# Edge convolution: the next step's comparison arrays are made before VectorE waits for the turned sums

### What is the reference?

```python
edge_index = jnp.stack([src, dst])
xn = _layernorm(x, axis=-1)
...
msg = jax.nn.relu(x[src] + edge_attr @ We + be)        # x is xn here; edge_attr is 100000 x 64
aggr = jax.ops.segment_sum(msg, dst, num_segments=N)   # N = 6250
z = (1.0 + GINE_EPS) * x + aggr
h = jax.nn.relu(z @ W1 + b1) @ W2 + b2
```

### Which lines change?

VectorE's three comparisons become a function `compare`, called once for step 0 ahead of the loop and then, for step k + 1, within step k: after the two additions and the copy of column numbers, and ahead of the wait for the turned sums. The last pair of steps is taken out of the loop, since the last step has no successor. The other engines' programs stay as they are.

```diff
-                with dve.Fori(0, S1 // 2) as i:
+                def compare(k, q, n):
+
+                    dve.wait_ge(s_am[q], n + q)
+                    nc.vector.tensor_tensor(inwin[:, q, :, :], ps_io[0:W1E, None, :].broadcast_to([W1E, B, P]),
+                                            rel[:, bass.ds(k * B, B)][:, :, None].broadcast_to([W1E, B, P]), ALU.is_equal).then_inc(s_win[q], 1)
+
+                    dve.wait_ge(s_cnt[q], n)
+                    cols = bass.ds(k * CB, CB)
+                    nc.vector.tensor_tensor(hot_hi[:, q, :, :], ps_io[:, None, 0:NHI].broadcast_to([P, CB, NHI]),
+                                            M["hi"][:, cols][:, :, None].broadcast_to([P, CB, NHI]), ALU.is_equal).then_inc(s_hi, 1)
+                    nc.vector.tensor_tensor(hot_lo[:, q, :, :], ps_io[:, None, :].broadcast_to([P, CB, P]),
+                                            M["lo"][:, cols][:, :, None].broadcast_to([P, CB, P]), ALU.is_equal).then_inc(s_hot, 1)
+
+                def step(i, q, more):
+                    k = 2 * i + q
+                    for h in range(2):
+                        dve.wait_ge(s_e[q], i * 2 + (h + 1))
+                        dve.wait_ge(s_g[q][h], i * 64 + 64)
+                        nc.vector.tensor_tensor(msg[:, q, h * HB:(h + 1) * HB, :].rearrange("p b d -> p (b d)"), ps_e[h][:, :],
+                                                xg[:, q, h * HB:(h + 1) * HB, :].rearrange("p b d -> p (b d)"), ALU.add).then_inc(s_sum, 1)
+                    dve.wait_ge(s_sum, 2 * k + 2)
+                    stage_next(i, q)
+                    if more:
+                        compare(k + 1, 1 - q, i + q)
+                    dve.wait_ge(s_nt, k + 1)
+                    dve.wait_ge(s_agg, k)
+                    add_window(bass.ds(k, 1), 1 - q)
+                    if q == 0:
+                        nc.vector.bn_stats(...)
+
+                compare(0, 0, 0)
+                with dve.Fori(0, LASTI) as i:
                     for q in range(2):
-                        k = 2 * i + q
...
+                        step(i, q, True)
+                step(LASTI, 0, True)
+                step(LASTI, 1, False)
```

More of the change, by code:

```diff
@@ L569, in add_window @@
                     nc.vector.tensor_tensor(here, ps_a[:, q, D:2 * D].rearrange("p (c n) -> p c n", c=KD), here, ALU.add).then_inc(s_agg, 1)
-                with dve.Fori(0, S1 // 2) as i:
-                    for q in range(2):
-                        k = 2 * i + q
[L575 to L597, removed]
@@ new lines, in step @@
+                def step(i, q, more):
[13 more added lines that the diff above has]
+                    if q == 0:
+                        nc.vector.bn_stats(M["bst"][:, bass.ds(i, 1), :].rearrange("p t s -> p (t s)"),
+                                           M["xn"][:, bass.ds(i, 1), :].rearrange("p t d -> p (t d)")).then_inc(s_stat, 1)
```

### Where does the old version spend its time?

The page is one execution under the profiler, slowest core; times in us unless marked ns, Lnnn a source line. Parts: engine busy times, 40 slices in busy tenths (PEclk is TensorE's granted clock), DMA queues, the critical chain, the costliest instruction groups (busy, mean ns, idle before and its releaser), DMA issues. The chain is left out here.

```text
span 3425.5 us, 34900 instructions
## 1 busy us (share of the span) xinstructions
PE 2535.4 (74%) x10528; PEld 1874.3 (55%) x10528; DVE 1606.1 (47%) x3183; ACT 707.2 (21%) x1077; POOL 1714.9 (50%) x1732
## 2 busy tenths in 40 slices
PE   3788888888888887779999978599999997000008
PEld 2566666666666664556666655366666665000006
DVE  6455555555555557666678788200000010000894
ACT  1121222222222223322332322121111111000005
POOL 1556665666566640002221213377777777777521
PEclk8787887887788878989999999799999999555559
DMA  6533333333344433210000000422222222111536
GB/s 224 183 105 109 107 108 105 107 106 108 104 114 114 111 88 104 75 57 25 25 15 24 25 9 2 81 54 54 53 54 54 54 54 54 17 17 17 165 122 277
DMA packets 223186, 280.86 MB, mean 82 GB/s; under 512 B 95826, under 2 KB 174696, under 8 KB 222090
## 3 DMA queue, kind: packets, MB, share of 16 engines
q0 software_dynamic: 68416, 133.35, 16.5%
q1 hardware_dynamic: 113866, 108.62, 10.5%
q10 hardware_dynamic: 40832, 38.01, 3.5%
HBM read 215.36 MB, written 64.48 MB: 82 GB/s over the span
## 5 line engine op out<-in xcount | busy, mean ns | idle before, releaser
L421 POOL DMA_INDIRECT xg<-xn_dram,gidx x784 | 743.8, 949 | 443.0 <-issue 226.8
L1962 POOL DMA_INDIRECT er<-row_dram,gi x784 | 740.0, 944 | 258.3 <-issue 214.3
L456 PE MATMUL ps_e<-we,eaT 65*128 65x256 f32 x1568 | 487.5, 466 | 68.0 <-DVE arena L588 61.3
L473 PE MATMUL ps_a<-arena 128*128 128x256 f32 x1568 | 498.4, 475 | 13.1 <-ACT arena L506 13.1
L473 PEld LDWEIGHTS ps_a<-arena 128*128 128x128 f32 x1568 | 388.7, 248 | 95.0 <-ACT arena L506 12.1
L456 PEld LDWEIGHTS ps_e<-we,eaT 65*128 65x128 f32 x1568 | 345.8, 232 | 132.1 <-DVE arena L588 72.3
L2268 PE MATMUL ps_c<-eo,shift 128*128 128x256 f32 x294 | 69.3, 394 | 449.8 <-ACT shift L2232 446.1
L2013 PE MATMUL ps_em<-zT_all,ew 128*128 (+2 forms) x832 | 352.6, 578 | 37.2 <-DMA eb_r<-in_eb 24.3
L2095 DVE TENSOR_TENSOR eo<-ps_en,eb_r 128x1024 f32<-128x1024 f32 (+1 forms) x52 | 60.5, 1163 | 662.8 <-PE ps_en L2023 662.8
L2023 PE MATMUL ps_en<-ew,hid 128*128 128x256 f32 x1568 | 347.4, 380 | 2.1 <-ACT hid L2060 2.1
L2023 PEld LDWEIGHTS ps_en<-ew,hid 128*128 128x128 f32 x1568 | 298.5, 191 | 62.3 <-issue 22.5
(11 more groups left out here) (286 smaller groups left out, 2860.5 us busy)
## 6 DMA issues: line engine op xcount, KB each, us to landing
eaT<-in_eaT SPq DMA_DIRECT2D x98, 256.0 KB
eo_dram<-eo ACTq DMA_DIRECT2D x48, 512.0 KB, 3.0
eo<-eo_dram SPq DMA_DIRECT2D x8, 2048.0 KB
xg<-xn_dram,gidx POOLq DMA_INDIRECT x784, 2.8
er<-row_dram,gi POOLq DMA_INDIRECT x784
xm<-xm_dram SPq DMA_DIRECT2D x24, 512.0 KB, 4.3
erow<-arena ACTq DMA_DIRECT2D x1, 10240.0 KB
eo<-eo_dram SPq DMA_DIRECT2D x17, 512.0 KB
```

What stands on the lines that cost most here:

```text
L421: pool.indirect_dma_start(xg[:, q, b, :], None, M["xn_dram"], bass.IndirectOffsetOnAxis(ap=gidx[:, q, b:b + 1], axis=0)).then_inc(s_g[q][b ...
L456: t = pe.matmul(ps_e[h][:, b * D:(b + 1) * D], eaT[:, q, h * HB + b, :], we[:, :], start=True, stop=True)
L473: t = pe.matmul(ps_a[:, q, 0:D], inwin[:, q, b, :], msg[:, q, b, :], start=(b == 0), stop=(b == B - 1), skip_group_check=True)
L1962: pool.indirect_dma_start(er[:, r, b, :], None, M["row_dram"], bass.IndirectOffsetOnAxis(ap=gi[:, r, b:b + 1], axis=0)).then_inc(s_get[r], 16)
```

### How long did it take before?

| | |
|---|---|
| measured, median of 3 | 3439.91 us |
| profiled execution, its own time | 3427.2 us |
| profiled execution, span | 3425.5 us |
| edge convolution's loop, first comparison to last turned sums added | about 84 to 1286 us of the span |
| 700 to 900 us: busy TensorE / VectorE / ScalarE / GpSimd | 169.37 / 107.21 / 40.64 / 121.72 us of 200 |
| 700 to 900 us: mean granted TensorE clock | 0.79 of full |
| 618 to 622 us, inside one step: granted clock | 0.50 |
| 625.6 to 627.8 us, the end of that step: granted clock | 1.00 |

### Faster or slower?

The kernel now needs 6.3% less time.

The kernel after the change takes 3218.08 us (median of 10 runs, 3216.22 to 3219.49) against 3441.02 us before (10 runs on the same chips). The ratio is 0.9365, 95% interval 0.9334 to 0.9396: about 223 us less, near the forecast of 3245 and inside its range.

What follows compares the result with a forecast made beforehand. The prediction took a round trip through four engines to bound the loop, with GpSimd's gathers the bound after the change. At a mean step of 10.2 us it summed 3440 - 182 - 10, about 3245 us, range 3205 to 3330.

Steps and rivals of the forecast that it cites:

- a round trip through four engines: In the loop before the change: one trip through four engines, not any single engine, sets the 12.1 us step.
- GpSimd as the new bound: In the loop after the change: GpSimd's gathers set the pace, the step falling from 12.1 to 10.0 us.
- pauses cost more than their length: TensorE's first projection after pauses: 3.68 us instead of 1.89, the granted clock being 0.50 in that part of a step.
- comparisons moved off the chain: VectorE's comparisons go into its standing time, so TensorE, which waited 1.37 us for the arrays, finds them ready.
- column numbers copied in time: GpSimd's 2.2 us a step of waiting for column numbers goes; step 12.1 to 10.0, 202 us over 96 steps.
- four groups of gathers: GpSimd before the change, where it waited little: four groups took 40.0 us, 10.0 a step.
- the mean step: In the loop after the change: put at 10.2 us.
- falls of the clock: TensorE's clock still falls now and then, about 3.5 us a fall; two buffers of gathered rows absorb most of it.
- what TensorE needs in a step at the full clock: TensorE in the loop: about 8.5 us a step at full speed, leaving 1.5 us to spare.
- The end of the loop: At the loop's end TensorE is a shorter way behind the last gather, which may give 10 us more.
- The slower case: TensorE's clock stays at the lower level throughout the loop: 15.5 us a step, 3766 us; chance of slower 0.03.

### Why was the prediction right, and what it did not say?

The prediction said that the loop would go from 12.1 us a step, a round trip through four engines, to the 10.0 us that GpSimd needs to issue eight gathers, and gave 3245 us, with a range of 3205 to 3330. Measured were 3218.08 us, 223 less than before.

**The main cause of the gain is TensorE's clock.** Before the change TensorE paused twice in a step, mostly 1.0 to 1.4 us for a comparison array and 0.63 us for the first addition, with 0.49 us of work between. Behind that the granted clock was often 0.50 (1.2 of 2.4 GHz), and the first projection and the first half's sums took up to 3.8 and 3.6 us instead of 2.0 and 1.9: 53 of 93 steps took 12.5 to 13.3 us, and 24 more, slow for a part of this work, 11.4 to 11.6. In the 16 steps in which the clock held, the same round trip, with pauses mostly as long, was 9.8 to 9.9 us, already under GpSimd's 10.0. So the pauses themselves cost nothing that GpSimd's gathers would not have cost; the fall of the clock did. This was shown on the old order: with the pauses filled by multiplications of zeros, and nothing moved, the clock in the loop was 1.00 and the kernel took 3217.36 us, the time of the change. A second run agrees: moving one of the three comparisons, 1.2 of 3.7 us, gave 3219.75 us, the whole gain, where a step shorter by 1.2 us alone would have left 86 us of it out.

The reordering gets there in two ways that no run parts. The clock falls less often, in 21 of 96 steps instead of 77 of 93, and a step without pauses takes TensorE only 7.53 us, so that a slow step of 12.4 us, of which ten are left in 96, is made up for by the next ones. In the old order a step at the full clock was 9.9 us, with nothing to make up with.

The Trainium skill, page TensorE: Matmul & The Clock Gate, section A second HAM failure mode: psum-queue depth-cycling, describes a kernel whose cycling through PSUM banks leaves TensorE frequent short idle spells between groups of matmuls, in which the clock swings between its two levels. The swing is in this trace too, behind pauses of another origin: clocks of 0.50 and 1.00 inside one step, and 0.79 to 0.80 on average before against 0.91 to 0.96 after.

**GpSimd as the new bound: right, and shown.** After the change one gather in eight left out took 119.2 us off, for the 96 x 1.25 = 120 expected of an issue that takes 1.25 us a gather. The same edit before the change gave a ratio of 1.0023 (0.9999 to 1.0048), so the bound really is a new one.

**What the prediction argued less than fully.** It named the clock as a reason why pauses cost more than their length, but then gave the gain to comparisons moved off the chain and column numbers copied in time. The old order with its pauses filled shows that neither move is needed. The trace of before had both numbers from which this follows, a 9.9 us step at the full clock and 10.0 us for the gathers; the prediction quotes only the second. Its four groups of gathers at 10.0 us each were already the old order at GpSimd's pace: as these gathers went out from 989.66 us on, TensorE's three steps from 986.33 to 1015.87 us took 29.54 us at a granted clock of 1.00.

**The terms that were mis-sized.** The prediction took 10.2 us as the mean step, 0.2 for falls of the clock, and 8.5 us as what TensorE needs in a step at the full clock, which left it 1.5 us to spare; the 7.53 us measured leave 2.5. From the start of the third step's gathers at 100.48 us to the end of the last gather at 1063.2 are 962.7 us, 10.03 a step over 96. The clock still falls (ten steps of 12.4 us and ten of 10.7), but the steps behind those run with few pauses or none and at the full clock, 7.7 to 8.9 us behind the 12.4 ones, and catch up before GpSimd has to wait: its waits for column numbers are 7.9 us in 86 steps. That is about 0.17 x 96 = 16 us of the 27 by which the forecast was too long. The end of the loop gave 13 us where 10 were put: from the last gather's end to the last addition's end it was 22.3 us and is 9.4. The remaining 8 us have no term of their own: the profiled execution before was itself 14 us under the median, and the spans of the two traces differ by 210.7 us, not 223.

**The slower case,** 3766 us, needed TensorE at the lower clock throughout. The granted clock of 0.91 to 0.96 in the loop rules it out here. The stages behind the loop kept their length: 2139.5 us of span before, 2142.2 after.

### What carries over to other kernels?

When a matmul takes twice its usual time at the head of a step, compare a step at the full clock with the next bound before pricing the wait: here the wait was worth nothing at the full clock and 2.1 us a step through the clock it cost. This loop, with room behind a steady bound, steadied itself: a late TensorE had few pauses or none, kept the full clock and caught up, 7.53 us of work in a step of 10. Where a pause can't be taken away, matmuls of zeros in it can be worth as much as a new order, here 3217.36 us against 3218.08. Let them start no sum in a PSUM bank in which another sum is open: where they did, the counts in that bank were spoiled, and a later stage issued 32 gathers instead of 784.

### What was not expected of the hardware?

Twenty-six and thirteen matmuls of zeros, 64 columns each, 0.92 and 0.54 us of work in a step of 10, took the granted clock in the loop from 0.79 to 1.00, and 215 us off the kernel. And GpSimd's issue of a gather of 128 rows kept its price, 0.945 to 0.947 us busy and 0.30 between, whether 105 or 131 GB/s were moved. Nor do pauses of one length have one effect: before the change, 1.23 or more and 0.63 us in a step came with a held clock and a step of 9.9 us as well as with a clock of 0.50 and one of 13.1.
